# The last layer of a routed feed-forward kernel: which output tiles are accumulated into memory, and the order of its stages

**Profile.** The page is one execution under the profiler, slowest core; times in us unless marked ns, Lnnn a source line. Parts: engine busy times, 40 slices in busy tenths (PEclk is TensorE's granted clock), DMA queues, the critical chain, the costliest instruction groups (busy, mean ns, idle before and its releaser), DMA issues.

```text
span 174.2 us, 3284 instructions
## 1 busy us (share of the span) xinstructions
PE 118.0 (68%) x690; PEld 85.5 (49%) x692; DVE 127.8 (73%) x544; ACT 92.8 (53%) x339; POOL 101.1 (58%) x123
## 2 busy tenths in 40 slices
PE   0349937258436973295899999997899899993000
PEld 0224414054425863232688888753688677672000
DVE  0576999999999584847587565448299999999700
ACT  2291947445495350201756666600678998996600
POOL 7565034577278878760067777770006878878860
PEclk9999999958555555559999999999999999999555
DMA  4895000010022033522346789305997221212100
GB/s 131 217 331 139 0 0 4 0 60 0 2 64 92 32 93 112 166 74 53 81 138 206 234 315 334 131 0 142 297 371 275 31 45 24 36 37 32 21 12 0
DMA packets 20659, 18.86 MB, mean 108 GB/s; under 512 B 4135, under 2 KB 18945, under 8 KB 20640
## 3 DMA queue, kind: packets, MB, share of 16 engines
q1 hardware_dynamic: 15392, 12.86, 24.3%
q0 software_dynamic: 3952, 5.39, 10.9%
q10 hardware_dynamic: 1296, 0.41, 0.9%
HBM read 9.78 MB, written 10.72 MB: 118 GB/s over the span
## 4 chain that ended last, share of the span: by engine, by line
DVE 22%; PE 20%; POOL 6%; issue 6%; DMA 6%; SPq 3%; ACT 1%; POOLq 1%; DVEq 0%
PE bank L863 7%; PE bank L876 6%; DMA rows<-sorted 3%; PE bank L855 3%; POOL sorted L546 3%; DVE rows L1192 3%; DVE mv L1187 3%; DVE rows L1178 3%; DMA sorted<-rows 3%; PE bank L878 2%; DVE rows L1202 2%; DVE rows L1214 2%; SPq L438 2%; DVE shift L1208 2%; DVE st L1183 2%
## 5 line engine op out<-in xcount | busy, mean ns | idle before, releaser
L557 POOL DMA_INDIRECT sorted<-rows x23 | 22.7, 988 | 17.0 <-DVE rows L1140 15.2
L876 PE MATMUL bank<-w_all,hT 128*128 x184 | 29.9, 285 | 3.1 <-ACT hT L700 2.1
L700 ACT ACTIVATE hT<-bank,w1s 128x128 f32<-128x128 f32 x92 | 28.4, 359 | 6.4 <-PE bank L863 6.2
L863 PE MATMUL bank<-xT,w1s 128*128 128x128 f32 x184 | 30.4, 288 | 0.0
L876 PEld LDWEIGHTS bank<-w_all,hT 128*128 128x128 f32 x184 | 24.1, 191 | 6.3 <-issue 5.5
L863 PEld LDWEIGHTS bank<-xT,w1s 128*128 128x128 f32 x184 | 25.2, 197 | 1.5
L693 ACT ACTIVATE xT<-bank 128x128 f32<-128x128 f32 x46 | 12.6, 273 | 23.1 <-PE bank L855 22.9
L566 POOL DMA_INDIRECT o<-rows x12 | 12.3, 1029 | 17.9 <-DVE rows L1214 14.4
L570 POOL DMA_INDIRECT o<-rows x11 | 17.9, 1630 | 3.4 <-issue 3.1
L546 POOL DMA_INDIRECT sorted<-rows x16 | 16.1, 1008 | 4.4 <-issue 3.8
L855 PE MATMUL bank<-ident,rows 128*128 128x128 f32 x46 | 14.0, 305 | 3.8 <-DVE rows L1133 2.1
(11 more groups left out here) (144 smaller groups left out, 270.7 us busy)
## 6 DMA issues: line engine op xcount, KB each, us to landing
rows<-sorted SPq DMA_DIRECT2D x23, 196.0 KB, 3.9
sorted<-fill SPq DMA_DIRECT2D x9, 196.0 KB
rows<-sorted SPq DMA_DIRECT2D x23, 68.0 KB, 2.1
xin<-in_L_attn_x SPq DMA_DIRECT2D x4, 256.0 KB, 3.7
w_all<-in_L_ffn_W SPq DMA_DIRECT2D x1, 1024.0 KB, 7.2
o<-rows SPq DMA_DIRECT2D x4, 256.0 KB
sorted<-rows POOLq DMA_INDIRECT x39
o<-rows POOLq DMA_INDIRECT x23, 3.0
```

The source lines that it names most:

```text
L557: g.indirect_dma_start(sorted2, bass.IndirectOffsetOnAxis(ap=rows2[:, s, at:at + 1].bitcast(I32), axis=0), rows2[:, s, :], None, bounds_ch ...
L700: ins = a.activation(hT[:, n % 3, j * P:(j + 1) * P], psH[n % 2][:, j * P:(j + 1) * P], ACT.Relu, bias=w1s[:, n % SLOT_TILES, H + j:H + j ...
L863: ins = t.matmul(psH[n % 2][:, j * P:(j + 1) * P], w1s[:, n % SLOT_TILES, j * P:(j + 1) * P], xT[:, n % 2], start=True, stop=True)
L876: t.matmul(psE[n % 2][:, 0:C], hT[:, n % 3, j * P:(j + 1) * P], w2f[:, bass.ds(e * (HC * C) + j * C, C)], start=(j == 0), stop=False)
```

**Starting point.**

| what | value |
|---|---|
| median of three runs | 176.64 us |
| profiled execution | 176.01 us, of which the span is 174.2 us |
| DVE busy in 140 to 150 us of the span | 10.00 us |
| PE, ACT, POOL busy in the same stretch | 9.55, 9.03, 8.16 us |
| DVE, ACT, POOL, PE busy in 160 to 174.2 us | 4.50, 3.00, 7.22, 0.00 us |

**Reference program.**

```python
# x is the stream after the attention layer; xn = _layernorm(x)
residual = boost = xn
for i in range(2):                       # top two experts of each token
    eo = relu(boost @ W1[e_i] + b1[e_i]) @ W2[e_i] + b2[e_i]
    outs.append(eo)
    boost = boost + 0.5 * eo             # only after the first choice
fused = gate_0 * outs[0] + gate_1 * outs[1]
inner = _layer_norm(residual + fused, ln_gamma, ln_beta)
out = x + _layernorm(inner)
```

**Modification.** The set of whole tiles becomes a table of 11 tiles, the last six of them without a gap; the other 12, tiles 0 to 2, 4, 6, 8 to 12, 14 and 16, accumulate. The lags of the second pass are new on ACT, PE and DVE. On PE a tile is turned one tile ahead of its hidden layer, where it was two.

```diff
+    WHOLE = (3, 5, 7, 13, 15, 17, 18, 19, 20, 21, 22)
         def whole(s):
-            return s % 2 == 0
+            return s in WHOLE
         def whole_before(s):
-            return (s + 1) // 2
+            return len([w for w in WHOLE if w < s])
...
# ACT
-            tile_pipeline([(2.35, lambda s: xT_copy(SLOT_TILES + s)), (3.49, lambda s: relu(SLOT_TILES + s)),
-                           (6.46, lambda s: deviation(0, s)), (8.27, lambda s: deviation(1, s)),
-                           (8.55, shifted_x1), (9.05, outer)])
+            tile_pipeline([(2.56, lambda s: xT_copy(SLOT_TILES + s)), (3.59, lambda s: relu(SLOT_TILES + s)),
+                           (5.86, lambda s: deviation(0, s)), (7.44, lambda s: deviation(1, s)),
+                           (8.3, shifted_x1), (8.4, outer)])
...
# PE
-            tile_pipeline([(-0.61, lambda s: turn(SLOT_TILES + s)), (1.39, lambda s: hidden(SLOT_TILES + s)),
-                           (2.68, lambda s: second(SLOT_TILES + s, second_expert[s]))])
+            tile_pipeline([(-0.79, lambda s: turn(SLOT_TILES + s)), (0.21, lambda s: hidden(SLOT_TILES + s)),
+                           (1.63, lambda s: second(SLOT_TILES + s, second_expert[s]))])
...
# DVE
-            tile_pipeline([(5.06, add_choice), (5.74, lambda s: stats2(0, s)), (6.01, lambda s: moments2(0, s)),
-                           (6.62, times_gamma), (6.74, lambda s: rstd2(0, s)), (6.86, inner),
-                           (7.28, lambda s: stats2(1, s)), (7.7, lambda s: moments2(1, s)),
-                           (8.21, lambda s: rstd2(1, s)), (8.48, outer_shift), (8.95, outer_sum)])
+            tile_pipeline([(5.45, add_choice), (5.72, lambda s: stats2(0, s)), (6.26, lambda s: moments2(0, s)),
+                           (6.65, times_gamma), (6.65, lambda s: rstd2(0, s)), (7.05, inner),
+                           (7.27, lambda s: stats2(1, s)), (7.51, lambda s: moments2(1, s)),
+                           (8.25, lambda s: rstd2(1, s)), (8.4, outer_shift), (9.22, outer_sum)])
```

**Outcome.** Faster: a run takes 1.1% less time than it did.

The kernel after takes 174.79 us (median of four runs, 174.53 to 175.1) where the kernel before took 176.63 (four runs, 176.47 to 179.21): ratio 0.9885, with a 95% interval from 0.9846 to 0.9925. The profiled execution has a span (the stretch that the profile covers) of 172.3 us where it was 174.2. Medians here are of all runs, while ratios leave disturbed runs out, so the two need not agree to the last digit.

The account below looks back on a forecast made before the run. The prediction took POOL's queue to set the end: the moment of its first scatter plus the sum of all. Terms -1.8 + 0.6 = -1.2 us put POOL's end near 167.6 and the time at 175.4 us, range 174.2 to 176.5.

Parts of the forecast that it names:

- an earlier first scatter: POOL's first scatter of the second pass: estimated at 129.9 us, 1.8 us earlier, since tile 0 now accumulates.
- a longer queue: POOL's scatters: 12 accumulating and 11 plain in place of 11 and 12 cost POOL 0.6 us more.
- a few tenths: Start of the second pass: the closer lags bring tile 0's shift forward by a few tenths of a microsecond.
- the accumulating path: Tile 0 at the start: after the shift it needs only ACT's one write, about half a microsecond, not DVE's outer sum.
- The step that was mis-sized: POOL's queue: an accumulating scatter takes 1.63 us and a plain one 1.03, so the new counts cost 0.6 us more.
- One behind the other: POOL's 23 scatters before the change: they follow each other with 0.30 us between them, so POOL's queue sets the end.
- The rest of the table: Tile order: early accumulating tiles keep POOL behind DVE and never dry; six plain ones, 1.33 us each, let it catch up.
- the lower bound: End of the kernel: if POOL caught up wholly with DVE, DVE's bound would give 174.5 us.
- The feared loss: ACT's new order: 0.1 us more square-root wait per tile moves DVE's last outer sum 2.3 us later, time about 177.8 us.

**Why the prediction was right.**

**The main cause.** POOL's queue of 23 output scatters ends the kernel before and after; it begins 1.64 us sooner (130.08 in place of 131.72 us) and takes 0.19 us less (36.88 in place of 37.07). Together that is the 1.83 us by which its end moved; the time fell by 1.84. That the queue, not DVE, sets the end after the change was shown twice. With two tiles more accumulating, DVE was done 0.51 us sooner and POOL 0.96 us later, and the kernel took 175.89 us. With tile 0 whole and tile 3 accumulating in its place, the first scatter started 0.85 us later, POOL ended 1.00 us later and DVE within 0.06 us of where it had (all measured from DVE's second sum of an expert's output), and the kernel took 175.64 us.

**The forecast** was 175.4 us in a range of 174.2 to 176.5, by -1.8 us for an earlier first scatter and +0.6 us for a longer queue. 174.79 was measured. The larger term held, the smaller one had the wrong sign: the sum, -1.2 us, was 0.6 us short of the -1.84 measured. Neither term speaks of the time beyond the profiled span, which grew by some 0.4 us (1.85 us before, 2.2 after); it came with the new table (2.2 with the old lags too), not with the lags (1.85 with them alone), and no run shows its cause.

**The first scatter, forecast 1.8 us earlier, came 1.64 us earlier**, but for more reasons than were given, and that the two are so near is partly luck. The forecast brought tile 0's shift (DVE's last step before ACT's write of an accumulating tile) forward by a few tenths and let the scatter follow about half a microsecond behind it. The shift came 0.92 us sooner, at 128.55 in place of 129.47, and the scatter 1.53 us behind it: ACT's write ended at 129.22, and 0.86 us passed from there to the scatter's start. The two errors nearly cancel. By the profiles the parts are:

| part | us | read from |
|---|---|---|
| PE's new order: first turn to DVE's first sum, 3.87 to 3.16 us | -0.71 | before and after |
| lags of DVE and ACT: first sum to first scatter, 6.80 to 6.50 | -0.30 | before and new lags with even tiles whole |
| tile 0 accumulates: the same distance, 6.50 to 5.65 | -0.85 | new lags with even tiles whole, and after |
| the first turn itself came later, 121.05 to 121.27 | +0.22 | before and after |

The forecast spoke of the accumulating path and of "a few tenths" from the lags; it did not see PE's part, where a wait for the third tile's rows had stood ahead of the first tile's product. That part varies: in the profiles whose granted clock stayed at 1.00 the first row's distance is 3.78 and 3.87 us with the old lags, 3.16 to 3.48 with the new ones. Nor did it see that table and lags need each other. With the table alone (new table, old lags) the first scatter came 0.29 us sooner, not 0.85 (5.21 in place of 5.50 us behind DVE's second sum): with the old lags ACT began tile 0's write 0.60 us behind the shift, with the new ones 0.18, and the shift itself comes 0.44 us later than with the new ones. The time of that kernel did not change measurably (ratio 0.9976, interval 0.9925 to 1.0027).

**The step that was mis-sized is the price of an accumulating scatter.** The forecast took the recorded mean, 1.63 us, as what one costs, and so made 12 of them in place of 11 a loss of 0.6 us. With all scatters held back until DVE, ACT and PE had nothing left to do, the same scatters took 1.56 us, and the whole queue 36.24 in place of 37.07 us. So 0.83 us of the queue before came from running beside the other engines. DVE's pair of tiles took 3.27 us, also with the scatters held back; POOL's own pair takes 3.20 us by the held scatters, and before the change POOL's pair was recorded at 3.27 as well, from tile 4 to tile 18 at a constant 0.87 to 0.91 us behind each tile: POOL went at DVE's pace while its records looked full. With the three tiles 5, 9 and 13 whole as well, POOL had 1.8 us less to do by the recorded means, and the queue grew by 0.85 us, about the price of three outer sums on DVE (0.78); where POOL then visibly waited it started 0.79 to 0.80 us behind a tile, hardly nearer than before. "One behind the other" was therefore not proof that POOL had no slack. After the change, from tile 9 on, scatters take 1.54 to 1.55 us where they follow one another, and the queue takes 36.88 us with 0.53 us (1.56 less 1.03) more to do: 0.11 us above the 36.77 that the held scatters' prices give.

**The rest of the table held.** The forecast said that early accumulating tiles give POOL a backlog and that the six plain ones let it catch up. The start of a scatter behind the end of its tile's last operation was 0.86 us at tile 0, 0.93 still at tiles 5 and 7, grew to 2.8 at tile 12 and fell to 1.16 at tile 20; only the last two tiles, which DVE finishes faster, brought it back to 1.5. With whole and accumulating tiles by turns from tile 3 on, and the head unchanged, POOL stayed at DVE's pace and the queue took 37.35 us: the place of the later tiles is worth 0.47 us in the profile. The times of that kernel (ratio 0.9926, interval 0.989 to 0.9962) are too coarse to confirm it. Only the lower bound was set too near: 174.5 us, for a POOL that catches up wholly, let the last scatter start 0.2 us behind DVE's end, while no scatter of any profile started less than 0.78 us behind its tile.

**The feared loss did not come.** The forecast named ACT's new order, with 0.1 us more of waiting for square roots in each tile, as the way to a slower kernel. ACT was busier, 9.79 of 10 us from 140 to 150, and DVE still 10.00 of 10; DVE ended 1.2 us sooner, not later.

**What stays open** is what in the other engines' work stretches a scatter. DVE, whose pace POOL's takes on, is the likeliest, but that is argued: ACT and PE were at rest too when the scatters were held back. It is not only a wait for the tile: with the table alone, accumulating scatters between plain ones recorded 1.62 to 1.64 us, and a pair 3.25 to 3.27, although POOL was 1.7 us behind; with tile 0 whole a pair late in the queue took 3.27 to 3.28 with POOL 3.2 us behind. The Trainium skill, "SBUF — State Buffer", section "Who interferes with whom", has DVE instructions with two SBUF inputs contend with GpSimd instructions that read SBUF. That would fit 1.63 beside DVE and 1.56 without, but no run here shows which instruction does it, and accumulating scatters that followed one another beside an equally busy DVE took 1.54 to 1.55.

**What to carry to other kernels.**

When two engines show the same pace to a hundredth of a microsecond, do not price a term by the recorded duration of either: hold one back until the other is done, and take its cost from there. When a queue ends a kernel, look first at what its first entry waits for, on every engine up to it; here the order on PE and the kind of tile 0 together gave more than the queue's own length. An order of stages and a table of what each tile does are one change: each of the two alone gave less. And set each run's time beside its span: here a table cost some 0.4 us beyond the span.

**What was not expected of the hardware.**

POOL's records hide how full it is. The space between two scatters stood at 0.30 us almost everywhere, whether POOL had a backlog of 2.8 us or went at DVE's pace; with three tiles more whole it opened to 0.77 us. The Trainium skill, "Perfetto Trace Analysis", section "GPSIMD Engine Instruction", advises to time such instructions by the spacing of their starts, not by the recorded duration. The traces here show that the setting counts as well: the spacing itself was 3.27 us a pair beside the other engines and 3.20 with them at rest.

What a run takes beyond its span hardly varies within a kernel and differs between kernels: 1.8 to 1.9 us before and with the new lags alone, 2.1 to 2.3 with the new table, whichever the lags. No profile here shows what it is spent on.

PE's granted clock fell to 0.50, the 1.2 GHz level, for some 3 us at the start of the second pass in three of the profiles: with the table alone, with tiles 5, 9 and 13 whole as well, and with tile 0 whole. With the table alone, the windows (busy time of PE, PEld, DVE, ACT, POOL; then granted clock, DMA share, GB/s) read:

```profile
120.00:122.00 2.00, 0.86 (x4) 0.28 (x2) 1.46 (x8) 0.28 (x1) 0.00 (x0) 1.00 0.90 271
122.00:124.00 2.00, 1.49 (x9) 1.28 (x9) 0.00 (x0) 1.18 (x4) 0.00 (x0) 0.85 0.95 291
124.00:126.00 2.00, 2.00 (x10) 1.66 (x9) 0.15 (x1) 0.79 (x3) 0.00 (x0) 0.50 0.98 325
126.00:128.00 2.00, 2.00 (x13) 1.81 (x13) 0.99 (x5) 0.97 (x4) 0.00 (x0) 0.79 1.04 364
```

PE was idle for over half of the two microseconds before, waiting for rows; the kernel after was as idle there (0.85 of 2.00 busy) and kept its clock at 1.00 in its profile. Where the clock fell, the distances between the engines' first operations are not to be compared; from DVE's second sum on they could be in the three.
